# Joining the exponential and the zero mask of two neighbouring score units into one instruction each

### What is the reference?

```python
def attention(x, qkv, wo):
    Q, K, V = jnp.split(x @ qkv.T, 3, axis=-1)
    q, k = rope(heads(Q)), rope(heads(K)); v = heads(V)          # (B, 16, S, 8)
    scores = jnp.einsum('bhsd,bhtd->bhst', q, k) / math.sqrt(8.0)
    scores = scores * jnp.tril(ones(S, S))
    scores = jnp.where(scores == 0.0, -jnp.inf, scores)
    attn = jax.nn.softmax(scores, axis=-1)
    return merge(jnp.einsum('bhst,bhtd->bhsd', attn, v)) @ wo.T

x = layernorm(x + attention(x, qkv, wo))
h = silu(x @ (w_gate / 127).T) * (x @ (w_up / 127).T)
out = layernorm(x + h @ (w_down / 127).T)
```

### What does the change do?

ScalarE and VectorE now skip the first unit of a pair (units 0 and 1, 2 and 3, and so on) and work on both banks, 1024 columns, in one instruction when the second is ready. A pair whose first unit sits in the last bank of the ring is not adjacent in PSUM and is still worked off unit by unit. For that the seven ring banks and o_acc become one PSUM tensor, and the plan puts extra items only ahead of the first unit of a pair.

```diff
--- before.py
+++ after.py
@@ -112,7 +112,7 @@
         extra = sorted((x for xs in extras for x in xs), key=lambda x: x[0])
         out = []
         for i, u in enumerate(units):
-            while extra and 2 * extra[0][0] <= i:
+            while extra and i % 2 == 0 and 2 * extra[0][0] <= i:
                 out.append(extra.pop(0)[1])
             out.append(u)
         return out + [it for _, it in extra]
@@ -180,10 +180,10 @@
         def sem(name):
             return ctx.enter_context(nc.semaphore(name))
 
-        slots = [ctx.enter_context(nc.psum_tensor(f"slot{i}", [P, 2, C], F32)) for i in range(3)]
-        o_acc = ctx.enter_context(nc.psum_tensor("o_acc", [P, C], F32))
-        side = ctx.enter_context(nc.psum_tensor("side", [P, C], F32))
-        banks = [slots[i // 2][:, i % 2] for i in range(RING - 1)] + [side[:]]
+        psum = ctx.enter_context(nc.psum_tensor("psum", [P, RING + 1, C], F32))
+        slots = [psum[:, 2 * i:2 * i + 2] for i in range(3)]
+        side, o_acc = psum[:, RING - 1], psum[:, RING]
+        banks = [psum[:, i] for i in range(RING)]
 
         ident = sb("ident", [P, P])
         ident_bf = sb("ident_bf", [P, P], BF16)
@@ -293,6 +293,23 @@
             if it in taking_turns:
                 return banks[ring.index(it) % RING]
             return {"q": slots[0][:, 0], "k": slots[0][:, 1], "xT": slots[1][:, 0]}[it[0]]
+
+        def first_of_pair(u):
+
+            return ring.index(scores[u // 2 * 2]) % RING
+
+        def in_pair(u):
+
+            return first_of_pair(u) < RING - 1
+
+        def pair_home(u):
+
+            return psum[:, first_of_pair(u):first_of_pair(u) + 2]
+
+        def pair_rows(u):
+
+            first = u // 2 * 2 % NP
+            return p_sb[:, first:first + 2]
 
 
 
@@ -592,11 +609,17 @@
                     nc.scalar.activation(ffT[:, it[1]], home(it)[:, 0:HID], ACT.Copy).then_inc(act_emptied, 1)
                 elif kind == "score":
                     u = scores.index(it)
+                    if in_pair(u) and u % 2 == 0:
+                        continue
                     wait_product(act, it)
                     if u >= NP:
                         act.wait_ge(pv_done, u - NP + 1)
-                    nc.scalar.activation(p_sb[:, u % NP], home(it), ACT.Exp,
-                                         scale=SCORE_SCALE).then_inc(exp_done, 1)
+                    if in_pair(u):
+                        nc.scalar.activation(pair_rows(u), pair_home(u), ACT.Exp,
+                                             scale=SCORE_SCALE).then_inc(exp_done, 2)
+                    else:
+                        nc.scalar.activation(p_sb[:, u % NP], home(it), ACT.Exp,
+                                             scale=SCORE_SCALE).then_inc(exp_done, 1)
                 elif kind == "outputs":
                     k = it[1]
                     last_unit = max(u for u, i in enumerate(scores) if i[1:4] == blocks[k])
@@ -706,12 +729,14 @@
                     rotate_step(dve, nc.vector, link, c, n, raw[:, n], step)
                 elif kind == "score":
                     u = scores.index(it)
+                    if in_pair(u) and u % 2 == 0:
+                        continue
                     dve.wait_ge(exp_done, u + 1)
-                    e = p_sb[:, u % NP]
-
-                    nc.vector.scalar_tensor_tensor(out=e, in0=home(it),
+                    e, bank = (pair_rows(u), pair_home(u)) if in_pair(u) else (p_sb[:, u % NP], home(it))
+
+                    nc.vector.scalar_tensor_tensor(out=e, in0=bank,
                                                    scalar=0.0, in1=e, op0=ALU.not_equal,
-                                                   op1=ALU.mult).then_inc(zeros_masked, 1)
+                                                   op1=ALU.mult).then_inc(zeros_masked, 2 if in_pair(u) else 1)
                 elif kind == "oT":
                     e, st = it[1], it[2]
                     wait_product(dve, it)
```

### What did one profiled run look like?

One profiled execution on the slowest core, in us unless ns is written; L12 is line 12 of the kernel. 1 busy time (PEld: TensorE's weight loads), 2 busy tenths in 40 slices (PEclk: granted clock), 3 DMA queues, 4 the chain that ended last, 5 costly groups with the idle time before them and its releaser, 6 DMA issues.

```text
span 300.0 us, 5068 instructions
## 1 busy us (share of the span) xinstructions
PE 239.2 (80%) x1643; PEld 109.0 (36%) x1643; DVE 234.0 (78%) x460; ACT 189.9 (63%) x375; POOL 104.6 (35%) x106
## 2 busy tenths in 40 slices
PE   3730059894999869999999579999997999996583
PEld 2310024443244234444234235335633233262462
DVE  1799037876489996787999938996899989995655
ACT  2330047796498838969988538899586889953120
POOL 8872400058000335949970000148131433122101
PEclk9985555999599959999999979999999999999787
DMA  7613232121310000002421111111010000001001
GB/s 225 186 42 122 71 130 98 58 82 79 125 76 1 2 1 17 1 20 74 152 93 68 82 82 82 35 80 55 1 37 0 0 3 0 2 0 36 2 0 36
DMA packets 10746, 16.91 MB, mean 56 GB/s; under 512 B 736, under 2 KB 9312, under 8 KB 9568
## 3 DMA queue, kind: packets, MB, share of 16 engines
q1 hardware_dynamic: 10192, 16.32, 15.2%
q10 hardware_dynamic: 528, 0.26, 0.3%
HBM read 12.39 MB, written 4.19 MB: 55 GB/s over the span
## 4 chain that ended last, share of the span: by engine, by line
PE 36%; DVE 34%; DMA 20%; issue 3%; SPq 3%; ACT 3%; POOL 1%; POOLq 0%; DVEq 0%; ACTq 0%
DVE p_sb L712 21%; PE slot L871 18%; PE o_acc L871 11%; DMA ks<-stacks_dram 10%; DMA stacks_dram<-parts 9%; PE side L871 4%; DVE y L757 2%; ACT p_sb L598 1%; SPq L407 1%; DVE st L747 1%; DVE parts L465 1%; DMA w_qkv<-in_L_attn_qkv_dram 1%; DVE y L739 1%; DVE rot L452 1%; SPq L388 1%
## 5 line engine op out<-in xcount | busy, mean ns | idle before, releaser
L712 DVE SCALAR_TENSOR_TENSOR p_sb<-slot,p_sb 128x512 f32<-128x512 f32 x250 | 156.6, 681 | 37.0 <-ACT p_sb L598 36.6
L598 ACT ACTIVATE p_sb<-slot 128x512 f32<-128x512 f32 x250 | 136.8, 608 | 56.9 <-PE slot L871 55.4
L871 PE MATMUL slot<-qs,ks 72*128 72x512 bf16 (+3 forms) x335 | 89.2, 342 | 31.5 <-DMA ks<-stacks_dram 26.2
L871 PE MATMUL o_acc<-p_sb,vs 128*32 128x512 f32 (+3 forms) x768 | 82.0, 515 | 1.8 <-ACT o_sb L606 1.1
L871 PEld LDWEIGHTS slot<-qs,ks 72*128 72x128 bf16 x335 | 29.9, 100 | 95.9 <-DVE p_sb L712 45.0
L518 POOL TENSOR_TENSOR rstd<-ve,minus_half 128x4 f32<-128x4 f32 x6 | 6.1, 1025 | 89.8 <-DVE ve L752 89.8
L871 PE MATMUL slot<-future,ident_bf 128*128 128x256 bf16 (+1 forms) x139 | 36.6, 264 | 0.0
L871 PEld LDWEIGHTS o_acc<-p_sb,vs 128*32 128x32 f32 x768 | 17.1, 110 | 34.2 <-issue 18.4
L712 DVE SCALAR_TENSOR_TENSOR p_sb<-side,p_sb 128x512 f32<-128x512 f32 x38 | 25.8, 680 | 3.7 <-ACT p_sb L598 3.6
L598 ACT ACTIVATE p_sb<-side 128x512 f32<-128x512 f32 x38 | 23.1, 609 | 7.1 <-PE side L871 6.9
L871 PE MATMUL side<-qs,ks 72*128 72x512 bf16 (+3 forms) x49 | 15.5, 354 | 6.2 <-DMA ks<-stacks_dram 5.0
(11 more groups left out here) (131 smaller groups left out, 248.8 us busy)
## 6 DMA issues: line engine op xcount, KB each, us to landing
qs<-stacks_dram SPq DMA_DIRECT2D x24, 192.0 KB
ks<-stacks_dram SPq DMA_DIRECT2D x8, 576.0 KB
stacks_dram<-parts SPq DMA_DIRECT2D x24, 128.0 KB, 2.3
x_sb<-in_L_attn_x_dram SPq DMA_DIRECT2D x3, 256.0 KB, 6.9
out_dram<-y SPq DMA_DIRECT2D x3, 256.0 KB, 2.3
cos_sb<-in_cos_dram SPq DMA_DIRECT2D x1, 512.0 KB, 4.5
sin_sb<-in_sin_dram SPq DMA_DIRECT2D x1, 512.0 KB, 6.1
x_sb<-in_L_attn_x_dram ACTq DMA_DIRECT2D x1, 256.0 KB, 4.0
```

The costliest lines, as they stand in the source:

```text
L598: nc.scalar.activation(p_sb[:, u % NP], home(it), ACT.Exp, scale=SCORE_SCALE).then_inc(exp_done, 1)
L712: nc.vector.scalar_tensor_tensor(out=e, in0=home(it), scalar=0.0, in1=e, op0=ALU.not_equal, op1=ALU.mult).then_inc(zeros_masked, 1)
L871: return nc.tensor.matmul(o, lhsT, rhs, start=start, stop=stop, **kw)
```

### How long did it take before?

| | |
|---|---|
| time, median of 3 runs | 303.19 us (302.1 to 303.75) |
| span of the profiled execution | 300.0 us, mean granted TensorE clock 0.904 |
| TensorE busy | 239.2 us (80%) |
| VectorE busy | 234.0 us (78%) |
| ScalarE busy | 189.9 us (63%) |
| GpSimd busy | 104.6 us (35%) |

### What happened to the run time?

Slower: a run takes 3.3% more time than it did.

With the change the kernel takes 312.02 us (310.63 to 313.49), against 303.21 us before. The medians are 8.8 us apart, 2.9%; the measured ratio, which is not simply the quotient of the medians, is 1.0327, 95% interval 1.0251 to 1.0403, so the change costs between 7.6 and 12.2 us. The median lies above the predicted range of 298.5 to 311.5 us. All ratios leave out executions more than 1.5% above the fastest of the same kernel, while medians and ranges hold every execution.

What follows compares the result with a forecast made beforehand. The prediction took VectorE's masks and TensorE, both nearly full in the attention stage, as the bound: 303.2 - 3.5 for shorter mask steps + 5.5 for later bank returns, about 305 us; predicted 305.0, range 298.5 to 311.5 us.

Steps and rivals of the forecast that it cites:

- The direction: Whole kernel: joined pairs give banks back later, costing more than the shorter mask steps save; 303.2 to about 305 us.
- The saving: VectorE's masks: a joined pair's step takes 1.12 us against 1.20, 0.08 us less; 3.5 us in all.
- the 44 pairs: Joined pairs among about 103 masks in the 62 us that VectorE's mask holds on the chain of waits; 3.5 us saved.
- the chain of waits: The waits that ended last over 300 us: VectorE's mask 21%, some 62 us; ScalarE's exponential only 1%.
- The price of the hand-over: Between TensorE and VectorE: a bank returns 2.26 us after the pair's second product, against 1.29 us; 5.5 us added together.
- The ten places: Where the chain of waits passes between TensorE and VectorE, as at 138.6 us; each costs 0.45 to 0.9 us more.
- The exponential, dismissed: ScalarE's exponential holds only 1% of the chain of waits, so what joining it saves is off the path.
- A share misread: TensorE's products with the values were given about as much of the chain of waits as VectorE's mask, some 62 us.
- The woven work: Extras woven between pairs of score units: moved by one unit at most, with no time charged.

### Why was the prediction wrong?

**The main cause.** ScalarE can start a joined exponential only when the pair's second score product is there, and hands on both units only at its end. With the exponential alone joined the kernel is 2.4% slower (309.01 us beside 301.51 us before on that chip), with the mask alone joined 0.9% (304.80 us); multiplied, these make about the 3.3% that the change costs, with nearly a per cent of uncertainty. A bank is in use for 3.72 us on average, from the first product into it to the end of the mask, instead of 3.07 us. By the traces of the two kernels the exponential starts 0.31 us later after a unit's product and lasts 0.36 us longer, the mask lasts 0.46 us longer, and the time between the two is 0.48 us shorter. There are seven banks for that, and they are short: the unchanged kernel with six is 1.2% slower. So TensorE waits longer for banks, 10.3 us in the stretch where the loss arises instead of 5.7 us. These 4.6 us are the largest part found of the 7.5 us by which that stretch grew, but not the whole. In the same stretch TensorE is busy for 3.6 us more with the same products, of which about 1.6 us fell into one spell at its lower clock; how the rest comes about is not shown.

**The direction, right.** The forecast was a loss of about 2 us, because joined pairs give banks back later and this costs more than the saved step. Both came, the loss larger. In the four kernels that differ in what is joined, holding time and loss rise together: 3.07 us (nothing joined), 3.47 us and 0.9% (mask), 3.64 us and 2.4% (exponential), 3.72 us and 3.3% (both). Holding time is not all that counts, though: with the value products moved to six units behind and nothing joined it stayed at 3.06 us, and 1.2% was lost.

**The saving, right in kind and a little too large.** The step of two masks was estimated to shrink by 0.08 us per pair, 3.5 us for the 44 pairs counted on the chain of waits; the trace has 1.131 us against twice 0.598 us, 0.065 us. The Trainium skill, VectorE: DVE Perf Modes, section on the TRN2 errata, states of instructions that read SBUF that the latency exposed between instructions is paid once by a large tile and once each by small ones. The trace agrees in kind. For 44 pairs 0.065 us each would be 2.9 us.

**The price of the hand-over, the step that failed.** The prediction charged the longer hand-over at about ten places, where the chain of waits passed between TensorE and VectorE, some 5.5 us in all. The measured loss is 8.8 us by the medians, so the price was that at least, and 11.7 us if the saving of 2.9 us was had in full and went under in it: about twice what was charged. The ten places were read from one chain in a kernel whose banks just sufficed. With banks in use for 0.65 us longer, waits appear at further places: TensorE's waits for a mask went from 10 to 17 in number.

**The exponential, dismissed.** The prediction set ScalarE aside because it held 1% of the chain. It counted the longer joined exponential in the hand-over, but gave no price to the time that a pair's first unit waits for the second product. Setting ScalarE aside was right of its saving and wrong of its hand-over: a joined exponential that starts late and ends late holds up VectorE and, through the banks, TensorE. This half costs more than the other, 2.4% against 0.9%. Part of its delay could have been read from the plan: the products with the values follow seven units behind, an odd number, so they stand between the two score products of 64 of the 123 joined pairs, and such a set takes about 1 us on TensorE. The first bank of a pair waits 1.06 us for its exponential, 0.43 us before. Moving these products out of the pairs, to six units behind, cut that wait to 0.57 us, and brought the changed kernel only from 1.0327 to 1.0245 of the time before; the same move made the unchanged kernel 1.2% slower. How the 2.4% of the exponential divides between these products, the wait for a second product as such and the longer instruction is not settled.

**A share misread.** The prediction gave the products with the values about as much of the chain as the masks. The page before has 11% for them, some 33 us, against 21%. The sum did not use it.

**The woven work, right.** The finishing work of an earlier chunk, woven between the score units, was expected to move by one unit at most, at no price; with that part of the change alone the kernel took 300.81 us beside 301.78 us, no difference.

### What carries over to other kernels?

An instruction over two buffers of a ring saves one fixed cost, here 0.065 us of 1.2 us, and in exchange starts when the later of the two is filled and gives both back at its end. Before joining, set the saving against the buffers' holding time and ask whether one buffer less would hurt (here it cost 1.2%). Look in the plan for what the producer does between the two halves of a pair, since the consumer now waits for that as well. A small share of the chain, here 1% for the exponential, says what a faster engine is worth, not what a later start or a later end of its work costs.

### What was unexpected of the hardware?

When the joined mask read its second operand from SBUF too, instead of a PSUM bank, it went from 1220 to 1457 ns on average, and GpSimd's work slowed with it, the scaling of rows from 798 to 2045 ns and the whole of GpSimd from 105.4 to 154.9 us busy; the kernel took 340.15 us. It is the overlap that costs: the 60 joined masks with no GpSimd instruction beside them took 1218 ns, as with a PSUM bank, and the 63 others 1685 ns. The Trainium skill, SBUF — State Buffer, section "Who interferes with whom", states that a VectorE instruction with two SBUF inputs contends with a GpSimd instruction that reads SBUF. The durations agree with that. Joining two exponentials saved less than joining two masks: 0.921 us against twice 0.477 us, 0.033 us for a pair.
